# Splitting the edge stage at the sort's second pass in a GNN layer kernel

## The diff under test

- The first pass of the sort is as before. The second pass only counts in the first stage: the running counts of each of the 14 chunks are copied to a table in SBUF (`run_tab`), two chunks a block step, and no rows are scattered there. The one-hots are made 14 tiles at a time in place of 49.
- A new pair stage takes the edges in the order of the first pass, gathers x (not h) by `dst`, normalizes it, runs the three MLPs, gates and halves, picks the final ranks from the table, and scatters finished rows of 650 words (four halves, the s message, key and attributes) to their sorted places. h is stored nowhere.
- A new border stage loads the sorted rows and does grams, inner products, sums, borders and accumulating scatters. Up to step 2 it has the first part of MLP 0 of node blocks 96 and 97 beside it; the first stage does 96 blocks in place of 98. The last matmul of these two blocks is done in the final stage.
- The loops of the final stage are unrolled in full.

```diff
-    NX = 14
+    NA = 96
+    ND = NB - NA
+    NX = 12
     CH = 7
-    OH = 49
     T = -(-E // P)
     CHUNKS = T // CH
     assert CHUNKS * CH == T
     FULL_P = E // T
...
+    C_S = 4 * F
+    C_KEY = 5 * F
+    WR = C_KEY + C_RBF
...
-        by_src = nc.dram_tensor("edges_by_src", [SRC_ROWS, W], fp32, kind="Internal").ap()
-        htab = nc.dram_tensor("node_h", [N, F], fp32, kind="Internal").ap()
+        by_src = nc.dram_tensor("edges_by_src", [SRC_ROWS, WR], fp32, kind="Internal").ap()
+        late_s3 = nc.dram_tensor("late_blocks_s3", [ND, P, BLOCK], fp32, kind="Internal").ap()
...
-            passes = (Pass(0, 0, 2, 4, 5, by_low), Pass(1, 49, 51, 53, 54, by_src))
-            LN_OPS = 20
-            batches = [(0, 2), (2, 2)] + [(b, min(4, NB - b)) for b in range(4, NB, 4)]
+            SCATTERS = 5
+            SECOND = 51
+            passes = (Pass(0, 0, 49, 2, 4), Pass(1, SECOND, 14, SECOND + 8, SECOND + 10))
+            assert passes[1].chunks + CHUNKS // 2 <= NA
+            batches = [(0, 2), (2, 2)] + [(b, min(4, NA - b)) for b in range(4, NA, 4)]
...
-                def store_h(b):
-                    s = b % 4
-                    sp.wait_ge(nrm_a, b + 1)
-                    if by_scalar(b) < TB:
-                        sp.wait_ge(nrm_v, by_vector(b + 1))
-                    if b == NB - 1:
-                        sp.wait_ge(h_stored[(b - 1) % 4], 16 * ((b - 1) // 4 + 1))
-                    sp.dma_start(xb_view(at(b), htab), xn[:, s, :, :]).then_inc(h_stored[s], 16)
...
+                def table(c):
+                    dve.wait_ge(s_run, CHUNKS + c + 1)
+                    if c == 0:
+                        dve.wait_ge(s_pay, 1)
+                    nc.vector.tensor_copy(run_tab[:, c, :], BANK_RUN[:, 0:LOW]).then_inc(s_tab, 1)
...
+                def gather(k, j):
+                    if k < G and j < tiles(k):
+                        if k >= 4 and j == 0:
+                            pool.wait_ge(nrm_done, k - 3)
+                        gather_tile(nc.gpsimd, x, yin, pay[:, k * TB + j, 1:2].bitcast(i32), k % 4, j, gathered[k % 4])
+                def scatter(k, j):
+                    if 0 <= k < G and j < tiles(k):
+                        t = k * TB + j
+                        if j == 0:
+                            pool.wait_ge(rank_done, k + 1)
+                            pool.wait_ge(head_done, k + 1)
+                            pool.wait_ge(msg_done, 3 * k + 3)
+                        pool.wait_ge(ab_done, t + 1)
+                        nc.gpsimd.indirect_dma_start(
+                            out=by_src, out_offset=bass.IndirectOffsetOnAxis(ap=rank_i[:, t:t + 1], axis=0),
+                            in_=pair_rows[:, k % 2, j, :], in_offset=None).then_inc(scattered[k % 2][j], 16)
+                pool.wait_ge(node["back"], 16)
+                for k in range(3):
+                    for j in range(TB):
+                        gather(k, j)
+                for i in range(G + 1):
+                    for j in range(TB):
+                        gather(i + 3, j)
+                        scatter(i - 1, j)
...
+                for k in range(2):
+                    stats(k, 0, TB)
+                    norm_steps(k, 1, LN_OPS + 1)
+                take_h(0)
+                dve.wait_ge(node["nrm_a"], NA)
+                rows_stored(dve)
+                for k in range(G):
+                    stats(k + 2, 0, 2)
+                    residual(k, 0)
+                    stats(k + 2, 2, TB)
+                    heads(k)
+                    picks(k, 0, 1)
+                    residual(k, 1)
+                    norm_steps(k + 2, 1, 7)
+                    message(k, 0)
+                    picks(k, 1, 2)
+                    residual(k, 2)
+                    norm_steps(k + 2, 7, 12)
+                    message(k, 1)
+                    picks(k, 2, 3)
+                    take_h(k + 1)
+                    norm_steps(k + 2, 12, LN_OPS + 1)
+                    picks(k, 3, 4)
+                    message(k, 2)
+                    ranks(k)
...
+                silu1(0)
+                rbf_T(0)
+                for k in range(G + 1):
+                    t = k - 1
+                    silu2(k, 0)
+                    gates(k)
+                    halves(t, 0)
+                    silu2(k, 1)
+                    norm(act, k + 1, 0)
+                    silu3(k, 0)
+                    halves(t, 1)
+                    norm(act, k + 1, 1)
+                    silu2(k, 2)
+                    norm(act, k + 1, 2)
+                    silu3(k, 1)
+                    halves(t, 2)
+                    norm(act, k + 1, 3)
+                    silu3(k, 2)
+                    silu1(k + 1)
+                    halves(t, 3)
+                    rbf_T(k + 1)
...
+                weights_ready(pe)
+                for k in range(G + 1):
+                    t = k - 1
+                    up(k, 0)
+                    gates(k)
+                    halves(t, 0)
+                    up(k, 1)
+                    down(k, 0)
+                    halves(t, 1)
+                    up(k, 2)
+                    down(k, 1)
+                    outp(k, 0)
+                    halves(t, 2)
+                    down(k, 2)
+                    outp(k, 1)
+                    rows_T(pe, k + 1)
+                    halves(t, 3)
+                    rbf_T(pe, k + 1)
+                    outp(k, 2)
...
+                def load(k):
+                    if k < G:
+                        n, first = tiles(k), k * BLOCK
+                        rows = by_src[first:first + n * P, :].rearrange("(t p) w -> p t w", p=P)
+                        if k >= 3:
+                            sp.wait_ge(sum_done, k - 2)
+                            sp.wait_ge(bd_ps, k - 2)
+                        if k >= 4:
+                            sp.wait_ge(row_done, k - 3)
+                            sp.wait_ge(bw_done, k - 3)
+                        with nc.allow_non_contiguous_dma(reason="one word of each row"):
+                            sp.dma_start(er[:, k % 4, 0:n, 0:C_RBF], rows[:, :, C_KEY:WR]).then_inc(rows_in[k % 4], 16)
+                            sp.dma_start(nxt[:, k % 4, 0:n], by_src[first + 1:first + n * P + 1, C_KEY:C_KEY + 1].rearrange("(t p) w -> p (t w)", p=P),
+                                         allow_slow_non_contiguous=True).then_inc(rows_in[k % 4], 16)
+                        sp.dma_start(pairs[:, k % 3, 0:n, :], rows[:, :, 0:C_KEY]).then_inc(main_in[k % 3], 16)
...
+                def add_rows(t):
+                    pool.wait_ge(u_done, t + 1)
+                    pool.wait_ge(row_done, t + 1)
+                    for j in range(tiles(t)):
+                        if t >= 1:
+                            pool.wait_ge(added[j], 16 * t)
+                        nc.gpsimd.indirect_dma_start(
+                            out=ysum, out_offset=bass.IndirectOffsetOnAxis(ap=row_i[:, t % 2, j:j + 1], axis=0),
+                            in_=rowout[:, t % 2, j, :], in_offset=None, compute_op=ALU.add).then_inc(added[j], 16)
+                rows_stored(pool)
+                pool.wait_ge(node["init"], 16 * (1 - (-SPARE // TB) + ZERO_BLOCKS))
+                for t in range(G):
+                    add_rows(t)
...
+                for s in range(STEPS):
+                    B, first = late_norm_steps_at(s)
+                    size = 10 if s < 4 else 5
+                    masks(s)
+                    if s == 0:
+                        key_masks()
+                    for d in late_stats_at(s):
+                        late_stats(d)
+                    late_norm_steps(B, first, first + size - 3)
+                    rows(s)
+                    products(s, 0)
+                    late_norm_steps(B, first + size - 3, first + size - 2)
+                    products(s, 1)
+                    late_norm_steps(B, first + size - 2, first + size - 1)
+                    products(s, 2)
+                    late_norm_steps(B, first + size - 1, first + size)
+                    products(s, 3)
+                    sums(s)
+                    if s == STEPS - 1:
+                        own_last_segments()
+                        joined_segments()
...
+                edges_T(0)
+                for s in range(STEPS):
+                    d = s - FIRST
+                    silu1(d)
+                    edges_T(s + 1)
+                    sums_out(s - 1)
+                    silu2(d)
+                    for j in range(TB):
+                        if s >= 1:
+                            norm(s, j)
+                    silu3(d)
+                    borders_out(s)
...
+                edges_T(0)
+                for s in range(STEPS):
+                    d = s - FIRST
+                    late_T(d)
+                    seg(s)
+                    if s == 0:
+                        key_rows()
+                    edges_T(s + 1)
+                    sums(s - 1)
+                    late_up(d)
```

(88 more changed lines are left out.)

1683 lines of the change are left out of this document (877 added, 806 removed).

## The program it belongs to

```python
h = relu(layernorm(x))
gs = rbf @ w_rs
gp = (rbf @ w_rp)[:, None, :] * pij[:, :, None]      # 3 components
gd = (rbf @ w_rd)[:, None, :] * dij[:, :, None]      # 5 components
xx = resmlp(h, 0)
xs, xp, xd = (resmlp(h, m)[idx_j] for m in (1, 2, 3))
s = xx + segment_sum(gs * xs, idx_i)
p = segment_sum(gp * xp[:, None, :], idx_i)
d = segment_sum(gd * xd[:, None, :], idx_i)
pa, pb = split(p @ w_pp, 2);  da, db = split(d @ w_pd, 2)
y = s + (pa * pb).sum(-2) + (da * db).sum(-2)
out = x + resmlp(y, 4)
# resmlp(x, m) = silu(x + silu(silu(x) @ w1 + b1) @ w2 + b2) @ wout
```

## Baseline

| | before |
| --- | --- |
| time, median of 3 (range) | 1194.93 us (1193.62 to 1196.12) |
| the profiled execution: its time, its span | 1192.67 us, 1190.9 us |
| granted TensorE clock, mean | 0.979 |
| PE / DVE / ACT / POOL busy | 93% / 55% / 64% / 39% |
| chain that ended last: PE / DVE / DMA / issue | 84% / 8% / 3% / 2% |
| DMA bytes, mean rate | 190.54 MB, 160 GB/s |

### Its profile

How to read it: one execution, slowest core, us unless ns; L and a number is a source line. 1 busy time by engine, 2 the same in 40 slices (tenths; PEclk the granted TensorE clock), 3 DMA queues, 4 the chain that set the end, 5 groups by cost and what they waited for, 6 DMA issues and landing times.

```text
span 1190.9 us, 23295 instructions
## 1 busy us (share of the span) xinstructions
PE 1111.6 (93%) x6835; PEld 759.5 (64%) x6835; DVE 658.1 (55%) x2466; ACT 758.7 (64%) x1425; POOL 460.2 (39%) x423
## 2 busy tenths in 40 slices
PE   1799999799999499999999999999769999999998
PEld 0567766577776266666666666666636666666665
DVE  9899895998893156556556556555522222222222
ACT  2388999399999355555655655655326666666665
POOL 3067773067764416556556556554410000000000
PEclk9999999899999799999999999999969999999999
DMA  7288889277774313333333333334347888888886
GB/s 219 71 276 266 256 255 302 109 247 255 250 239 175 78 22 49 55 57 50 53 58 48 53 60 46 56 57 82 54 108 226 261 255 259 255 262 262 254 261 200
DMA packets 162765, 190.54 MB, mean 160 GB/s; under 512 B 57957, under 2 KB 82445, under 8 KB 162414
## 3 DMA queue, kind: packets, MB, share of 16 engines
q1 hardware_dynamic: 124636, 144.39, 41.0%
q0 software_dynamic: 23920, 19.29, 10.5%
q10 hardware_dynamic: 14112, 25.70, 5.6%
HBM read 93.01 MB, written 96.30 MB: 159 GB/s over the span
## 4 chain that ended last, share of the span: by engine, by line
PE 84%; DVE 8%; DMA 3%; issue 2%; POOL 2%; SPq 1%; ACT 0%; POOLq 0%; ACTq 0%; DVEq 0%
PE bank L976 7%; PE quad L964 7%; PE bank L1489 6%; PE bank L811 6%; PE quad L968 5%; PE quad L795 5%; PE bank L1499 5%; PE bank L1563 4%; PE quad L804 4%; PE bank L1531 4%; PE bank L1564 4%; DVE onehot L589 3%; PE quad L956 3%; PE quad L780 2%; PE quad L1573 2%
## 5 line engine op out<-in xcount | busy, mean ns | idle before, releaser
L1164 POOL DMA_INDIRECT node_sums<-rowout,row_i x98 | 155.0, 1581 | 187.8 <-ACT rowout L1426 165.3
L900 DVE TENSOR_TENSOR rowout<-bank,xin 128x512 f32<-128x512 f32 x98 | 67.8, 692 | 242.1 <-PE bank L976 242.1
L976 PEld LDWEIGHTS bank<-wo_sb,s 128*128 128x128 f32 x784 | 102.8, 191 | 47.8 <-issue 47.8
L811 PEld LDWEIGHTS bank<-wo_sb,s 128*128 128x128 f32 x784 | 102.8, 191 | 47.5 <-issue 47.5
L1197 DVE SCALAR_TENSOR_TENSOR h<-bank,b_sb,hT 128x512 f32<-128x512 f32 (+1 forms) x75 | 55.5, 740 | 138.8 <-PE bank L1499 138.8
L431 POOL DMA_INDIRECT edges_by_src<-pay,rank_i x98 | 97.3, 993 | 80.3 <-DVE rank_i L619 48.4
L431 POOL DMA_INDIRECT edges_by_low<-pay,rank_i x98 | 99.0, 1010 | 67.6 <-DVE rank_i L619 37.7
L72 POOL DMA_INDIRECT yin<-node_h,er x98 | 94.8, 968 | 53.1 <-issue 29.2
L709 ACT ACTIVATE xn<-xin,nbias,rnorm 128x128 f32<-128x128 f32 x210 | 101.6, 491 | 17.7 <-DVE nbias L535 17.7
L484 DVE BATCH_NORM_STATS2 stat<-xin 128x6 f32<-128x128 f32 x392 | 105.3, 284 | 8.9 <-DMA xin<-in_x_dram 8.8
L976 PE MATMUL bank<-wo_sb,s 128*128 128x128 f32 x784 | 103.5, 275 | 0.9 <-DVE rowout L900 0.9
(11 more groups left out here) (193 smaller groups left out, 2350.5 us busy)
## 6 DMA issues: line engine op xcount, KB each, us to landing
xin<-in_x_dram SPq DMA_DIRECT2D x196, 256.0 KB, 4.0
node_h<-xn SPq DMA_DIRECT2D x98, 256.0 KB
node_sums<-rowout SPq DMA_DIRECT2D x98, 256.0 KB
yin<-node_sums SPq DMA_DIRECT2D x98, 256.0 KB, 4.0
out_dram<-rowout ACTq DMA_DIRECT2D x98, 256.0 KB, 3.8
border_sums_by_tile<-border_sums SPq DMA_DIRECT2D x24, 256.0 KB, 2.1
pay<-edges_by_low POOLq DMA_DIRECT2D x1, 2058.0 KB, 10.3
edges_by_low<-pay,rank_i POOLq DMA_INDIRECT x98
```

The lines of the kernel that those rows point to most:

```text
L811: last = nc.tensor.matmul(BANK_O[:, j * P:(j + 1) * P], s3[:, (k - 3) % 3, j * P:(j + 1) * P], wo_sb[:, m, :], start=True, stop=True)
L976: last = nc.tensor.matmul(BANK_O[:, j * P:(j + 1) * P], s3[:, s, j * P:(j + 1) * P], wo_sb[:, m, :], start=True, stop=True)
L1164: nc.gpsimd.indirect_dma_start(out=ysum, out_offset=bass.IndirectOffsetOnAxis(ap=row_i[:, t % 2, j:j + 1], axis=0), in_=urow[:, t % 2, j, ...
```

## On the chip

Slower: a run takes 22.8% more time than it did.

| | before | changed |
| --- | --- | --- |
| time, median | 1194.73 us (10 runs) | 1467.78 us (10 runs) |
| ratio, 95% interval | | 1.2278 (1.2232 to 1.2323) |
| span of the profiled execution | 1190.9 us | 1464.9 us |

The account below looks back on a forecast made before the run. It took TensorE to bound the edge stage before the change; +91 us for the split groups, +12 for a stage border, -20 in the first stage and -10 at its hand-over gave about +70: 1262 us, range 1215 to 1315.

Parts of the forecast that it names:

- TensorE bounds the edge stage before: Edge stage before the change: TensorE busy 431.86 of 440 us, VectorE with 250 us of work, about 18.1 us a group.
- The pair stage takes 13.8 us a group: First half of the cut edge stage: TensorE needs 13.2 us a group, VectorE near 12 in order, so 13.8 taken.
- The border stage takes 8 us a group: Second half of the cut edge stage: VectorE 6.3 us in series, GpSimd's four scatters 6.3 us, estimated 8 us a group.
- the allowance for hand-overs: Border stage: PSUM hand-offs among segments, gram, products and borders, and 1.3 MB of reloaded rows, bring a group to 8 us.
- The first stage gains 20 us: First stage: two blocks fewer, no second scatter's drain, most of 9 us TensorE idle around the second pass gone; about -20 us.
- One more stage border costs 12 us: Cutting each edge group into two stages adds one more stage border, priced at +12 us.
- the hand-over from nodes to edges gains 10: First stage's hand-over to the edges, now prefetched: -10 us.
- edge term: Edge groups: 13.8 + 8.0 - 18.1 is +3.7 us, +91 us over 24.5 groups; +93 with +12 and -10.
- the other side: Strongest case against slower: halves at 12.5 and 5.5 us a group, first stage saves 35 us, 1175 us; faster 0.1.

## Afterwards

### Why the prediction had the direction right and the size wrong

The prediction said slower by about 68 us, 1262 us with a range of 1215 to 1315 us. The kernel took 1467.78 us, ratio 1.2278 (1.2232 to 1.2323), outside the range and four times the forecast change. Two steps account for most of it. The sum had no term for a change in the final stage, which lost 95 us, and the border stage was priced at 8 us a group and took 10.7.

**The main cause, stated outright.** The 273 us have two parts. About 98 us are the price of the split itself: MLPs and sums of the edges no longer share one instruction stream, so the VectorE and GpSimd work of the sums is no longer hidden behind TensorE's matmuls. With the three waits below taken away, TensorE's idle time in the edge part is 63 us longer than before the change and its busy time 36 us longer. About 189 us are three waits that the change brought with it, two by new load orders and one by a buffer count left as it was, and each undone by an edit that left the split alone. First, in the final stage, x is loaded three blocks ahead in the same queue in front of the node sums (94 us). Second, in the border stage, the scattered rows still have two buffers, which a shorter group makes too few (76 us). Third, in the first stage, x is loaded ten blocks ahead, not twelve (21 us). With all three mended the changed kernel took 1278.62 us, ratio 1.0707 (1.0669 to 1.0744). Against them stand 17.1 us that the first stage gained, less 2.5 us in the final stage.

**TensorE bounds the edge stage before, and its work is not reduced: right.** TensorE was busy for 431.86 of 440 us there. Over the whole edge part its busy time even grew, from 460.0 to 510.5 us. What the change did was to move idle time into it: in the pair stage TensorE is busy for 279.21 of 300 us and in the border stage for 164.88 of 270 us.

**The pair stage takes 13.8 us a group, with 13.2 us of TensorE work: slightly low.** It took 14.5 us (349.5 us from the first up-matmul of group 0 to the last one of group 24, which is a little over 24 groups). TensorE's work was 13.3 us a group, as forecast (332.75 us for 25 groups), and it idled for 1.0 us a group, nearly all of it ahead of the first matmul of a group. The wait there from 440 to 740 us (total, times, longest):

```profile
PE bank L1075 <- ACT eR L996: 20.8, 21, 1.1
```

The chain of waits at 509 us shows what stands ahead of that matmul in one group: at the end of each group the last residual, a few norm steps and two rank picks stand on VectorE ahead of the copy of h, on which ScalarE and then TensorE wait.

```profile
508.32 0.87 PE bank L1085 x2
...
509.22 0.75 DVE h L880
...
511.28 0.42 DVE picked L914 x2
511.70 0.61 DVE hT L872
...
512.88 0.57 ACT xin L1013
513.44 0.17 ACT eR L996
...
513.75 1.10 PE bank L1075 x2
```

From 509.19 to 513.75 us nothing on this chain is TensorE's work, though TensorE has other matmuls to do meanwhile and idles for only 0.97 us at its end. No run changed this order, so that it costs the 1.0 us a group is read from the waits and not shown by an experiment.

**The border stage takes 8 us a group, from 6.3 us of VectorE work, 6.3 us of scatters and hand-overs: the step that failed inside the edges.** It took 10.7 us. The busy times were near (GpSimd's 98 scatters took 157.0 us, 6.4 us a group, and VectorE's 141.95 us are 5.7 us a group), and with four buffers in place of two for the summed rows and their indices the stage ran at 7.6 us. The forecast left out two things. GpSimd needs 0.30 us between two scatters, so its pace is 7.5 us and not 6.3; the allowance for hand-overs covered that. What nothing covered is that a pace holds only while a buffer is free: the index step of group t waited for the landing of group t-2, 76.7 us in all, and the landings it waited for took 6.6 to 8.6 us beside the reload of 1.3 MB a group. Before the change the same two buffers cost nothing (no index step waited for a landing), because a group took 18.1 us.

**The final stage: no term in the sum, put at nothing without a reason, and the largest miss.** The change rewrote its loop, and the description of the change speaks only of unrolling. But SyncE's loads also changed their order, in lines that the diff above leaves out:

```diff
-                    load_y(k, -2)
-                    if not k.peeled or k.c:
-                        load_x(k, 0)
...
+                for b in range(NB):
+                    load_y(b + 3)
+                    load_s3(b + 2)
+                    load_x(b + 3)
```

Before, step k loads the node sums (`load_y`) of block k+2 and x of block k; after, both are loaded for block b+3. The stage went from 306.2 to 401.3 us. With x loaded one block ahead and all else as changed it took 307.7 us; and the kernel before with only the new load order took 1314.80 us. The data for this were in the code and in the profile of the kernel before: the load of x waits for a finished row, the next node-sum load stands behind it, and at 3.1 us a block and 4.0 us from issue to landing (the page before gives that median; the changed kernel has 3.0 us, and up to 5.0) a lead of one block isn't enough.

**The first stage gains 20 us: wrong by another late load.** It lost 6.0 us. With x loaded twelve blocks ahead it gained 14.6 us against the kernel before (377.4 against 392.0 us), near the forecast, and largely where the forecast put it: TensorE's idle time between 130 and 260 us, around the second pass, fell from 9.05 to 0.8 us. The change shortened the lead from twelve blocks to ten, while statistics are taken nine blocks ahead, so a load had one block's time to land, and VectorE waited 64.4 us for x in place of 8.8 us. With the lead restored 30.4 us of this wait are left.

**One more stage border costs 12 us, the hand-over from nodes to edges gains 10: about right.** From the last output matmul of the first stage to the first matmul of the edge MLPs it was 16.0 us (392.0 to 408.0) and is 1.8 us (398.0 to 399.8), a gain of 14 us. Between pair and border stage 8.7 us pass until the first segment matmul, and the first group then waits until 773 us for the border keys, whose load stands behind 2.6 MB of reloaded rows in the queue.

**What made the total miss.** With the three waits mended, the measured change of the edges is +98.2 us against +93 forecast (91 + 12 - 10), and that of the first stage -17.1 against -20. It was a sum for a kernel without new waits. That its edge term came out within about 5 us is in part luck: the pair stage was forecast 0.7 us a group too low (17 us in all) and the border stage, once mended, about 0.5 us too high (12 us), and these nearly cancel. The forecast's own terms also add up to +73 us, not to the +70 and +68 that it went on with. For the other side it named 1175 us, by 12.5 and 5.5 us a group and 35 us saved in the first stage; with its +12 and -10 these terms give about 1159 us. No run came near either.

**What stays open.** The 98 us also hold the work that was moved into the pair stage (normalizing gathered rows, picking ranks); no run separates it from the cut itself. Nor is it shown why the new load order costs 119 us in the rolled loop and 94 us in the unrolled one. The VectorE order at the end of a pair group was not changed in any run, and with four buffers no run changed GpSimd's pace, by which the border stage then goes at 7.6 us a group.

### What to carry to other kernels

When a diff rewrites a load loop, work out for each load how many block steps lie between the event that lets it issue and its use, counting what stands ahead of it in the same queue, and hold that against the measured landing time: here 3.1 us of lead against 2.8 to 5.0 us of landing cost 94 us in a stage whose arithmetic had not changed. A buffer count that was free at 18.1 us a group may bind at 8, so when a stage is made shorter, follow every buffer's loop through its slowest landing, and not through the median one (8 us against 3.9 us here). And splitting a stage that TensorE fills uncovers the other engines' serial work: price the new stage by its slowest loop, not by TensorE's share.

### What the runs showed of the hardware

**The clock follows the idle time.** After 7.45 us in which TensorE waited for VectorE's products, two inner-product matmuls take 0.43 us in the chain of the changed kernel's border stage (at 911.30 us). The granted clock from 910.5 to 913.0 us was 0.50, which is 1.2 GHz, and from 917 to 919 us 1.00. After a wait of 6.05 us that ended at 773.15 us it was 0.50 too; at 776.58 us two of these matmuls still take 0.43 us, and from 777.01 us, in the same chain and with the clock at 1.00, 0.23 us:

```profile
776.58 0.43 PE quad L1626 x2
777.01 0.23 PE quad L1625 x2
```

The granted clock was 0.81 of the full 2.4 GHz over the border stage, and 0.96 once four buffers had taken most of the waits away, so part of the border stage's loss is matmuls at 1.2 GHz. The Trainium skill ("TensorE: Matmul & The Clock Gate", HAM oscillation — how this bites in real kernels) tells of a kernel in which each wait for a DMA between bursts of matmuls makes the next burst start cold; this trace agrees, with 0.43 us against 0.23 us, though here the wait at 903 us was for VectorE, which itself waited for scatters to land.

**Landing times depend on who else moves data.** The same accumulating scatter of 128 rows landed after a median of 3.3 us in the kernel before, 3.9 us beside the reload, 6.2 us when the reload and the scatters ran without pause (249 GB/s), and 3.3 us again when the reload was left out. The scatters that the border stage of the changed kernel waited for took 6.6 to 8.6 us; without the reload such scatters took 3.4 to 4.8 us.

**Issuing a scatter takes GpSimd the same time under load.** An accumulating scatter of 128 rows kept GpSimd busy for a median of 1.57 us, with 0.30 us to the next one, in the kernel before (54 GB/s) and with four buffers (249 GB/s) alike.
